# A graph network kernel: the first filter product in one round over four PSUM banks

### What does this kernel compute?

```python
def ssp(x): return jax.nn.softplus(x) - LN2
h = jnp.maximum(_layernorm(x), 0.0)
# layer 0, with e = A = adj
g  = jnp.exp(coeff * (e[..., None] - offsets) ** 2)        # 64 offsets
h_ = ssp(jnp.einsum('bijg,fg->bijf', g, W1) + b1)          # first filter product
Wf = jnp.einsum('bijf,gf->bijg', h_, W2) + b2              # second filter product
rf = jnp.einsum('bjd,fd->bjf', h, Wa)
Wf = Wf * adj[..., None]
y  = jnp.einsum('bjf,bijf->bif', rf, Wf * adj[..., None])
x  = x + (ssp(y @ Wd1.T + bd1) @ Wd2.T + bd2)
# layer 1, applied twice
h = jnp.maximum(_layernorm(x), 0.0)
step = lambda h: swish(jnp.einsum('bij,bjd->bid', adj, h) @ W + b)
x = x + step(step(h))
```

### What was edited?

The first product of graph b-2 goes in one round in slot 2, over four banks: the last 128 columns of each half into the two banks that hold the message sum (`psY`) and the small products (`psM`), 512 columns of each half into the two banks of `psX`. ScalarE reads the two parts with two exps and takes one ln over all. The neighbour products (`hn1`, `hn2`) go into a bank of `psX`. Row transposes and offsets move from slot 2 to slot 0, and the exp that makes `gau` from slot 1 to slot 9 of the step before. The test for the general path moves from step NB+3 to NB.

```diff
         psT = ps("psT", [P, 4, 4, P])
-        psY = ps("psY", [P, 4, P])
         psX = ps("psX", [P, 2, 512])
-        psM = ps("psM", [P, 4, P])
+        psZ = ps("psZ", [P, 2, 4, P])
+        psY, psM = psZ[:, 0], psZ[:, 1]
         psA = psM[:, 0:2, :]
+        psF = psZ[:, :, 3, :]
+        psH = psX[:, 0, 0:2 * P].rearrange("p (k n) -> p k n", k=2)
-        FLAGS_STEP = NB + 3
+        FLAGS_STEP = NB
+        def pair_use(pair_of, read, per, add):
+            return lambda b: (pair_of(b), read, per * pair_of(b).pair + add)
+        W1_USE = ("w1", lambda b: (b + -2, "ex_d", 2 * (b.n - 2) + 1))
+        BANK_USES = [[("e", pair_use(lambda b: b + -E_STEP, "x2_d", 1, 1)), W1_USE,
+                      ("z2", pair_use(lambda b: b + -Z2_STEP, "zs_d", 2, 2)),
+                      ("adjT", ...), ("rank", ...)],
+                     [("z1", pair_use(lambda b: b + -Z1_STEP, "zs_d", 2, 1)), W1_USE,
+                      ("h1T", ...), ("d", ...), ("rf", ...)]]
-        ROUNDS = [slice(0, 3 * P), slice(3 * P, HALF)]
-        ROUND_SLOT = [4, 6]
+        def gates_read(pe, b):
+            s = b + -E_STEP if b.p2 == 0 else b + -Z1_STEP
+            if s.within(NB):
+                pe.wait_ge(S["hn_c1" if b.p2 == 0 else "hn_c2"], s.pair + 1)
+        MAIN = 4 * P
+        W1_SLOT = 2
...
+            def first_product(b):
+                e = b + -2
+                pe.wait_ge(S["gau_d"], e.n + 1)
+                bank_free(pe, b, "w1")
+                wait(pe, S["yT_d"], e.n - 1)
                 for s in range(2):
+                    mm(psF[:, s, :], W1T[s * NG:(s + 1) * NG, :], gau[s * NG:(s + 1) * NG, MAIN:HALF])\
+                        .then_inc(S["x_d"], 1)
+                rows, pairs = e.n + 2, e.pair + 2 + e.p2
+                pe.wait_ge(S["erow_d"], min(rows, NB))
+                pe.wait_ge(S["oo_d"], min(pairs, NB // 2))
+                gates_read(pe, b + -1)
+                for s in range(2):
+                    mm(psX[:, s, :], W1T[s * NG:(s + 1) * NG, :], gau[s * NG:(s + 1) * NG, 0:MAIN])\
+                        .then_inc(S["x_d"], 1)
...
             def filters(b, t, e, u):
-                if u in (0, 3):
-                    pe.wait_ge(S["hid_d"], 2 * e.n + (2 if u else 1))
+                if u == 0:
+                    pe.wait_ge(S["hid_d"], e.n + 1)
...
             def scatter(e, t):
                 if t == 0:
                     wait(pe, S["yT_d"], e.n)
                     pe.wait_ge(S["rfb_d"], e.pair + 1)
                     pe.wait_ge(S["adjQ_d"], e.pair + 1)
+                    pe.wait_ge(S["ex_d"], min(2 * e.n + 3, 2 * NB))
...
-                    bank_free(pe, b, "hn1")
-                    both(lambda k: mm(psA[:, k, :], hs[0][:, k, :], ...)).then_inc(S["hn_p1"], 1)
+                    wait(pe, S["ex_d"], min(2 * b.n - 2, 2 * NB))
+                    both(lambda k: mm(psH[:, k, :], hs[0][:, k, :], ...)).then_inc(S["hn_p1"], 1)
... (hn2 in the same way)
-                if b.n == FLAGS_STEP + 1:
+                if b.n == FLAGS_STEP + 2:
...
-                    if t in ROUND_SLOT and (b + -2).within(NB):
-                        first_product(b + -2, ROUND_SLOT.index(t))
+                    if t == W1_SLOT and (b + -2).within(NB):
+                        first_product(b)
                     if e.within(NB):
                         filters(b, t, e, u)
                         filters(b, t + 1, e, u + 1)
-                    if t == 2:
+                    if t == 0:
                         rows_and_offsets(b)
... VectorE: the copy of oo in slot 1 instead of 2, SILU2_SLOT [2, 5, 8] instead of [2, 4, 8]
-            def hidden(e, c, stage):
+            def hidden(e, stage):
+                ex_at = ex[:, :].rearrange("p (s n) -> p s n", s=2)
                 if stage == 0:
+                    wait(act, S["hid_d"], e.n)
+                    act.wait_ge(S["x_d"], 4 * e.n + 2)
+                    a(ex_at[:, :, MAIN:HALF], psF, ACT.Exp, bias=b1c).then_inc(S["ex_d"], 1)
+                    act.wait_ge(S["x_d"], 4 * e.n + 4)
+                    a(ex_at[:, :, 0:MAIN], psX[:, :, :], ACT.Exp, bias=b1c).then_inc(S["ex_d"], 1)
                 else:
+                    act.wait_ge(S["ex_d"], 2 * e.n + 2)
+                    wait(act, S["gw_d"], TILES * e.n - TILES)
+                    a(hid[e.p2][:, :], ex[:, :], ACT.Ln, bias=half_c[:, :], scale=0.5).then_inc(S["hid_d"], 1)
...
                 for t in range(TILES):
                     if t % 2 == 1:
                         chunk_copies(b, t)
-                    if t == 1 and rounds:
-                        ... exp of dsq into gau, graph b-2
-                    if t == 2 and m.within(NB):
+                    if t == 1 and m.within(NB):
                         ... copy of psE into erow
+                    if t == 2 and odd and s_1.within(NB):
+                        silu(s_1.pair, 1, 0)
+                    if t == 3 and rounds:
+                        hidden(f, 0)
-                    if t == 2 and odd and prep:
+                    if t == 3 and odd and prep:
                         ... copy of psA into h1T
-                    if t == 3 and odd and s_1.within(NB):
-                        silu(s_1.pair, 1, 0)
-                    if t == 3 and even and s_2.within(NB):
+                    if t == 4 and even and s_2.within(NB):
                         silu(s_2.pair, 2, 0)
-                    if t == 4 and rounds:
-                        hidden(f, 0, 0)
                     if t == 5 and rounds:
-                        hidden(f, 0, 1)
+                        hidden(f, 1)
-                    ... hidden(f, 1, 0) in slot 6 or 7, hidden(f, 1, 1) in slot 7
+                    if t == 7 and m.within(NB):
+                        ... dsq of graph b-1 (was in slot 9)
                     if t == 9:
                         ... a(hnT[:, :, :], psH instead of psA, ACT.Copy)
+                    if t == 9 and m.within(NB):
+                        ... exp of dsq into gau, graph b-1
```

More of the change, by code:

```diff
@@ L237, in steps @@
                 step(Batch(n))
[L239 to L244, removed]
+        def pair_use(pair_of, read, per, add):
[3 more added lines that the diff above has]
+                      ("z2", pair_use(lambda b: b + -Z2_STEP, "zs_d", 2, 2)),
+                      ("adjT", pair_use(prep_pair, "adjT_d", 1, 1)), ("rank", pair_use(prep_pair, "rank_c", 1, 1))],
+                     [("z1", pair_use(lambda b: b + -Z1_STEP, "zs_d", 2, 1)), W1_USE,
+                      ("h1T", pair_use(rf_pair, "h1T_d", 1, 1)), ("d", pair_use(lambda b: b + -D_STEP, "ds_d", 1, 1)),
+                      ("rf", pair_use(rf_pair, "rf_d", 1, 1))]]
         def bank_free(pe, b, use):
@@ L252, in bank_free @@
                     at = len(BANK_USES[b.p2]) - 1
-                _, pair_of, read, per, add = BANK_USES[b.p2][at]
-                if pair_of(b).within(NB):
-                    pe.wait_ge(S[read], per * pair_of(b).pair + add)
+                of, read, count = BANK_USES[b.p2][at][1](b)
+                if of.within(NB):
+                    pe.wait_ge(S[read], count)
                     return
                 at -= 1
-        ROUNDS = [slice(0, 3 * P), slice(3 * P, HALF)]
-        ROUND_SLOT = [4, 6]
+        def gates_read(pe, b):
[4 more added lines that the diff above has]
+        W1_SLOT = 2
         @block.sync
@@ L327, in _ @@
             pe.wait_ge(S["w_cast"], 6)
[L329 to L337, removed]
-                for s in range(2):
[L339 to L342, removed]
+            def first_product(b):
[3 more added lines that the diff above has]
+                wait(pe, S["yT_d"], e.n - 1)
+                for s in range(2):
+                    mm(psF[:, s, :], W1T[s * NG:(s + 1) * NG, :], gau[s * NG:(s + 1) * NG, MAIN:HALF])\
[7 more added lines that the diff above has]
+                        .then_inc(S["x_d"], 1)
             def operands(b, t):
@@ L428, in rest_products @@
                     pe.wait_ge(S["adjT_d"], d + 1)
-                    bank_free(pe, b, "hn1")
-                    both(lambda k: mm(psA[:, k, :], hs[0][:, k, :], adjT[s.pair % RING][:, k, :])).then_inc(S["hn_p1"], 1)
+                    wait(pe, S["ex_d"], min(2 * b.n - 2, 2 * NB))
+                    both(lambda k: mm(psH[:, k, :], hs[0][:, k, :], adjT[s.pair % RING][:, k, :])).then_inc(S["hn_p1"], 1)
                 s, d = b + -Z1_STEP, (b + -Z1_STEP).pair
@@ L437, in rest_products @@
                     pe.wait_ge(S["st_d"], 2 * d + 1)
-                    bank_free(pe, b, "hn2")
-                    both(lambda k: mm(psA[:, k, :], hs[1][:, k, :], adjT[s.pair % RING][:, k, :])).then_inc(S["hn_p2"], 1)
+                    wait(pe, S["ex_d"], min(2 * b.n - 2, 2 * NB))
+                    both(lambda k: mm(psH[:, k, :], hs[1][:, k, :], adjT[s.pair % RING][:, k, :])).then_inc(S["hn_p2"], 1)
                 s, d = b + -Z2_STEP, (b + -Z2_STEP).pair
@@ L451, in step @@
             def step(b):
```

(51 more changed lines are left out.)

### Where does the old version spend its time?

How to read it: one execution, slowest core, us unless ns; L and a number is a source line. 1 busy time by engine, 2 the same in 40 slices (tenths; PEclk the granted TensorE clock), 3 DMA queues, 4 the chain that set the end, 5 groups by cost and what they waited for, 6 DMA issues and landing times.

```text
span 827.4 us, 20898 instructions
## 1 busy us (share of the span) xinstructions
PE 763.5 (92%) x5638; PEld 664.6 (80%) x5638; DVE 678.2 (82%) x2865; ACT 671.5 (81%) x1377; POOL 484.1 (59%) x707
## 2 busy tenths in 40 slices
PE   3799999999999999999999999999999999999972
PEld 2578888888888888888888888888888888888762
DVE  3778888888888888888888888888888888988662
ACT  2577888888898888889889888888988888888853
POOL 4745665765567566556756655675665567655110
PEclk9999999999999999999999999999999999999985
DMA  3111121112112111111211211212021111101100
GB/s 105 40 43 52 53 60 37 47 59 60 37 59 60 45 38 59 60 37 59 60 50 33 59 60 37 59 59 58 26 60 59 49 48 52 46 27 44 53 8 13
DMA packets 46882, 40.67 MB, mean 49 GB/s; under 512 B 4784, under 2 KB 38192, under 8 KB 46768
## 3 DMA queue, kind: packets, MB, share of 16 engines
q1 hardware_dynamic: 46768, 39.35, 16.0%
HBM read 34.81 MB, written 4.52 MB: 48 GB/s over the span
## 4 chain that ended last, share of the span: by engine, by line
PE 87%; ACT 5%; DVE 4%; issue 3%; DMA 0%; POOL 0%; ACTq 0%; SPq 0%; DVEq 0%; POOLq 0%
PE psT L320 41%; PE psY L320 18%; PE psM L320 13%; PE psX L320 11%; ACT KG L765 1%; ACT rf L816 1%; PE psM L413 1%; PE psM L402 1%; PE psX L389 1%; DVE Wsc L520 1%; DVE zsig L562 1%; DVE msg L528 1%; DMA cst<-in_packed 0%; DVE parts L608 0%; ACT zexp L738 0%
## 5 line engine op out<-in xcount | busy, mean ns | idle before, releaser
L320 PE MATMUL psT<-parts,Q 128*128 128x384 f32 (+1 forms) x1280 | 268.8, 332 | 9.0 <-DVE Wsc L520 5.5
L520 DVE SCALAR_TENSOR_TENSOR Wsc<-KG,cst,psT 128x128 f32<-128x128 f32 x640 | 195.8, 343 | 73.3 <-ACT KG L765 68.4
L879 POOL TENSOR_TENSOR Q<-Qbeg,Qend 128x640 fp32r<-128x640 f16 x128 | 182.0, 1444 | 101.9 <-DVE Qend L539 100.6
L320 PEld LDWEIGHTS psT<-wT,hid 128*128 128x128 f32 x1280 | 168.7, 190 | 56.9 <-issue 56.1
L320 PE MATMUL psT<-wT,hid 128*128 128x128 f32 x1280 | 208.0, 285 | 1.0 <-DVE msg L528 0.4
L320 PEld LDWEIGHTS psT<-parts,Q 128*128 128x128 f32 x1280 | 193.0, 192 | 12.2 <-DVE Wsc L520 4.2
L765 ACT ACTIVATE KG<-psT 128x512 f32<-128x512 f32 x320 | 188.8, 590 | 10.4 <-PE psT L320 10.0
L320 PE MATMUL psY<-Wsc,msg 128*128 128x128 f32 x1280 | 196.7, 276 | 0.0
L528 DVE SCALAR_TENSOR_TENSOR msg<-psT,eT,KG 128x128 f32<-128x128 f32 x640 | 193.3, 343 | 1.5 <-PE psT L320 1.3
L320 PEld LDWEIGHTS psY<-Wsc,msg 128*128 128x128 f32 x1280 | 170.9, 192 | 1.6
L861 POOL TENSOR_SCALAR tt<-mv 128x2 f32<-128x2 f32 x64 | 22.7, 354 | 189.9 <-DVE mv L510 187.6
(11 more groups left out here) (90 smaller groups left out, 1202.9 us busy)
## 6 DMA issues: line engine op xcount, KB each, us to landing
eb<-edge_values SPq DMA_DIRECT2D x128, 160.0 KB, 3.1
xin<-in_x SPq DMA_DIRECT2D x32, 128.0 KB, 3.0
adjin<-in_adj SPq DMA_DIRECT2D x32, 128.0 KB, 3.0
xpost<-in_x SPq DMA_DIRECT2D x32, 128.0 KB, 3.0
out<-res SPq DMA_DIRECT2D x32, 128.0 KB, 2.8
edge_values<-erow SPq DMA_DIRECT2D x64, 5.0 KB
cst<-in_packed SPq DMA_DIRECT2D x1, 582.5 KB, 4.0
iota<-in_slots SPq DMA_DIRECT2D x1, 320.0 KB, 5.2
```

The costliest lines, as they stand in the source:

```text
L320: return nc.tensor.matmul(o, a, b, start=start, stop=stop)
L520: v.scalar_tensor_tensor(Wsc[b.p4][:, t * P:(t + 1) * P], KG[b.p4][:, t, 0, :], tcol[:, t:t + 1], psT[:, bank(b, t), 1, :], ALU.is_equal, ...
L879: g.tensor_tensor(Q[m.p2][:, part], Qbeg[:, part], Qend[:, part], ALU.subtract)\
```

### How fast was the old version?

| | |
|---|---|
| median of 3 runs | 828.19 us |
| span of the profiled execution | 827.4 us |
| TensorE busy | 763.5 us (92%) |
| TensorE weight load busy | 664.6 us (80%) |
| VectorE busy | 678.2 us (82%) |
| ScalarE busy | 671.5 us (81%) |
| GpSimd busy | 484.1 us (59%) |
| chain that ended last | TensorE 87%, ScalarE 5%, VectorE 4% |
| two steps in the steady part | 24.0 us (the expand of slot 2 of an odd step starts at 403.49 us and again at 427.52 us) |

### What was predicted before the run?

TensorE was taken to set the pace, 92% busy with 87% of the chain that ended last. Savings of 38 us, additions of 99 and 1 us off gave 828 - 38 + 99 - 1 = 888, taken as 880 us, range 850 to 902.

### What happened to the run time?

Slower: a run takes 17.9% more time than it did.

The changed kernel takes 977.31 us (median of 4 runs, 977.18 to 978.12) against 828.22 us (827.97 to 829.32): ratio 1.1794, 95% interval 1.1778 to 1.1811. The profiled execution spans 975.5 us, 827.4 us before. The prediction was 880 us, in a range of 850 to 902.

A forecast was written before the change was run, and what follows sets the result against it.

The forecast's parts named there:

- The stop of TensorE: Slot 2, every step: TensorE waits until ScalarE has read the small banks behind KG; about 1.25 us, times 64 = 80 us added.
- The wait for oo: Odd steps: the round must wait for the copy of oo; 0.6 us in 32 steps = 19 us added.
- since ScalarE and VectorE gain slack while TensorE waits: Whole kernel: the other two engines gain slack during TensorE's waits, so the sum of 888 us was taken as 880 us.
- The 21 us for the neighbour products: Neighbour products leave the bank that the copy of rf holds, which ends TensorE's wait of 20.9 us, counted as saved.
- One round instead of two: First filter product: one round fewer saves about 0.26 us independent of columns, 64 x 0.26 = 17 us at most.
- The other side: If ScalarE read the small banks while TensorE had work queued: only 38 us of savings stay, about 792 us; faster, chance 0.08.
- the earlier test for the general path: Test for the general path made earlier: worth 1 or 2 us saved, entered as 1 in the sum.

### Why was the prediction right in direction and far too small?

**The main cause.** The change puts the whole round of the first product ahead of the filter products in TensorE's slot 2. ScalarE's copy KG of that slot waits for the filter products, so it waits for the round as well, and VectorE, which works from KG, waits with it; and since ScalarE's exp of the small banks stands behind KG, TensorE then stops for ScalarE. With the filter products issued ahead of the round, and nothing else different, the changed kernel took 865.2 us instead of 977.3: 112 of the 149 us lost come back. Most of it is the stop of 1.36 us in every step, 87 us by distances between starts; some 16 us are the round's wait for oo, which falls from 0.75 to about 0.26 us a pair of steps.

**The stop of TensorE: right, a little low.** The prediction had TensorE stop in every step until ScalarE has read the part of the round in the small banks: 1.25 us a step, 80 us in all, for filter products, KG and exp in a row. The trace has 1.36 us a step, 87 us, and the wait ends with the exp of the small banks, as forecast. By the Trainium skill (PSUM — Partial Sum Buffer, PSUM bank collisions raise a hardware error), accesses to PSUM are to be guarded by bank and quadrant of partitions, in the simple version by bank, and not by address. No run here shows a collision; the traces show what the wait for a borrowed bank costs when its reader comes late.

**The wait for oo: right, a little low.** In odd steps the round must wait until VectorE has copied the offsets oo out of its bank. I took 0.6 us in each odd step, 19 us; it was 0.75 us, 24 us.

**The step that failed: "since ScalarE and VectorE gain slack while TensorE waits".** I took 8 us off the sum for this. It is the other way round: what they wait for is TensorE's filter products, so a TensorE that is busy with the round or stopped leaves them without work. VectorE's idle time behind KG rose from 73 us to 128 us, its busy time stayed at 677 us, and in slots 8 and 0 TensorE waits for its messages: 1.83 us a pair of steps, 59 us. Smaller waits for results of ScalarE and VectorE (the hidden layer, yT, the row transposes) add 1.31 us a pair, 42 us. The sum had no term for either. With ScalarE's exp moved ahead of KG the stop of TensorE vanished, 87 us by its size, but the time fell by 56 us only, to 920.9 us: VectorE still idled 2.60 us at KG in odd steps, and the expands' idle time rose from 33 to 55 us. So 31 us of what the stop had cost came back as waits for ScalarE and VectorE. They did catch up by that much while TensorE stood still, but on a lag that the change itself had made, and came out later than before the change, not earlier.

With the filter products ahead of the round the stop was gone and VectorE's gap at KG was 0.53 us, but the expands idled 41 us, not less than the 33 us of the changed kernel and far more than the 9 us before. The waits for messages are thus measured, and shown to be missing from the sum; that lost work behind the round is their only cause is not shown.

**The 21 us for the neighbour products: wrong as a gain.** I counted TensorE's wait for the bank of rf as time that ends with it. The neighbour products moved alone, on the kernel before, gave 828.9 us, ratio 1.0001 (0.9991 to 1.0010): of the 0.94 us by which they had come late, 0.19 us stayed, and 0.79 us came back at the next expand as a wait for VectorE's message. VectorE was already just in time in that stretch, and the wait for rf hid it. That this is also why the messages became a limit so soon in the changed kernel is my reading; no run isolates it.

**One round instead of two: mis-sized.** I took 0.26 us a graph, 17 us, from the lengths of the records. By distances between starts it was about 0.40 us, 26 us: a round of 384 columns took 0.84 us and one of 256 took 0.63, so 128 columns of each half cost 0.21 us and 0.21 us do not depend on columns; and in the kernel before a round also began 0.10 us and ended 0.11 us later than products without one (0.77 against 0.67 us, 0.55 against 0.44). By the Trainium skill (TensorEngine Tiling (Array Packing), Key Properties), a change of tiling mode drains TensorE. No run here shows whether these products over 64 rows change it, nor tells a drain from other causes of the 0.40 us.

**The other side: wrong too.** The prediction said that with ScalarE's read in time only the savings would stay, about 792 us (828 - 38 is 790). With the filter products ahead of the round the read is in time, TensorE does not stop for it, and the kernel took 865.2 us. That forecast, too, had no term for the messages, and counted the 21 us of the neighbour products.

**What stays open.** With the filter products ahead of the round the kernel is still 36 us slower than before. 6.5 us of this came back when one operation of VectorE, zsig of even steps, went back to its old slot (858.7 us). ScalarE's single long ln was tried by cutting it in two: that made this kernel 15 us slower (880.4 us) and the changed kernel only 3 us faster (974.0 us). The expands' idle time fell by 5 to 7 us in both, but the row transposes then waited about 25 us in all. The rest shows as waits for messages in slots 8 and 0; which part of the new order on ScalarE and VectorE makes them was not isolated. Nor was the earlier test for the general path tried by itself, for which I had taken 1 or 2 us.

### What carries over to other kernels?

In a software pipeline where an engine feeds others, find for each piece of work that you move who waits behind it in program order. Here one long piece that fed nobody at once, put ahead of a short one that two engines waited for, made the kernel 112 us slower than the same piece put behind it. When a buffer is borrowed, its reader must come early in its own engine's order as well, not behind an operation that waits for the borrower's next work. And a wait on the busiest engine is a gain only if the next release is not due at the same moment: look at how close the other engines' last results come in before counting it.

### What was not expected of the hardware?

VectorE's zsig, whose inputs zs and zln both lie in SBUF, took 0.41 to 0.42 us when GpSimd's Q did not run, and 1.51 us when it began 0.18 us behind the start of Q, whose two parts take 2.95 us together: it ended at 415.85, and the first of the two parts, at half of the 2.95 us, would end at about 415.6. With the filter products ahead of the round, where it overlapped Q in both kinds of steps, its mean over the run was 1046 ns, and 704 ns with zsig of even steps back in slot 4. By the Trainium skill (SBUF — State Buffer, Who interferes with whom), a VectorE instruction with two SBUF inputs contends with a GpSimd instruction that reads SBUF, and the ports that they share are locked for one of them at a time; the trace agrees, with 1.51 us for an operation of 0.42. In odd steps the kernel before had it too (1.21 us for zsig at 408.80, Q from 408.32).
